# A gated graph layer's last stage: order of the gate products, the blend on VectorE, and the last two row tiles turned by feature halves

**Profiler page.** One profiled execution on the slowest core, in us unless ns is written; L12 is line 12 of the kernel. 1 busy time (PEld: TensorE's weight loads), 2 busy tenths in 40 slices (PEclk: granted clock), 3 DMA queues, 4 the chain that ended last, 5 costly groups with the idle time before them and its releaser, 6 DMA issues.

```text
span 391.4 us, 9211 instructions; the slowest of 8 cores (390.1 to 391.7 us)
## 1 busy us (share of the span) xinstructions
PE 373.8 (96%) x3312; PEld 327.7 (84%) x3312; DVE 300.8 (77%) x714; ACT 250.8 (64%) x516; POOL 92.2 (24%) x103
## 2 busy tenths in 40 slices
PE   7789999999999999999999999999999999999990
PEld 7669888888897877988889888997898988889990
DVE  4979999997567696658879959988677885355785
ACT  2899999997778588985789878954233143121330
POOL 2100152077700032048100340011850100101231
PEclk9999999999999999999999999999999999999996
DMA  6779788920000872042467730114200000000011
GB/s 168 235 178 201 203 188 195 208 49 2 3 2 13 193 173 55 2 98 93 93 148 172 157 109 2 57 29 131 86 2 0 3 0 2 0 0 2 3 54 54
DMA packets 16044, 32.86 MB, mean 84 GB/s; under 512 B 2816, under 2 KB 2816, under 8 KB 15488
## 3 DMA queue, kind: packets, MB, share of 16 engines
q1 hardware_dynamic: 16000, 32.28, 33.6%
HBM read 14.44 MB, written 1.05 MB: 40 GB/s over the span
## 4 chain that ended last, share of the span: by engine, by line
PE 85%; DVE 4%; DMA 3%; issue 3%; ACT 2%; SPq 1%; POOL 0%; DVEq 0%; ACTq 0%
PE all_turn_bank L934 15%; PE all_dense L317 9%; PE all_dense L319 9%; PE all_dense L318 9%; PE all_score_bank L927 8%; PE all_mix_bank L948 8%; PE all_bank L317 5%; PE all_bank L318 5%; PE all_bank L319 5%; PE all_bank L1198 4%; PE all_bank L1197 3%; DMA shared_adj_arrived<-adj 2%; PE all_dense L905 1%; DMA all_stack<-shared_parts 1%; PE all_bank L1201 1%
## 5 line engine op out<-in xcount | busy, mean ns | idle before, releaser
L1258 ACT ACTIVATE all_prob<-all_prob,all_low 128x512 f32<-128x512 f32 x128 | 91.5, 718 | 8.3 <-DVE all_low L1504 7.7
L934 PE MATMUL all_turn_bank<-shared_ident,all_prob 128*128 128x128 f32 x512 | 73.2, 274 | 0.7 <-ACT all_probT L1264 0.4
L934 PEld LDWEIGHTS all_turn_bank<-shared_ident,all_prob 128*128 128x128 f32 x512 | 59.4, 140 | 11.7 <-issue 3.7
L927 PE MATMUL all_score_bank<-all_stack 128*128 128x512 f32 x128 | 50.8, 444 | 0.8 <-DMA all_stack<-shared_parts 0.8
L1504 DVE CUSTOM_DVE_ANT_0 all_prob<-all_score_bank,shared_bias_arrived 128x512 f32<-128x512 f32 x64 | 42.5, 684 | 6.4 <-PE all_turn_bank L934 4.8
L1264 ACT ACTIVATE all_probT<-all_turn_bank 128x512 f32<-128x512 f32 x73 | 42.0, 591 | 7.3 <-PE all_turn_bank L934 7.0
L1504 DVE CUSTOM_DVE_ANT_0 all_prob<-all_score_bank,shared_no_edge 128x512 f32<-128x512 f32 x64 | 42.6, 683 | 1.7 <-PE all_score_bank L927 1.3
L1512 DVE COPY all_probT<-all_turn_bank 128x512 f32<-128x512 f32 x55 | 37.2, 683 | 3.0 <-PE all_turn_bank L934 2.9
L948 PE MATMUL all_mix_bank<-all_probT,all_value 128*32 128x128 f32 x1024 | 33.2, 275 | 0.0
L948 PEld LDWEIGHTS all_mix_bank<-all_probT,all_value 128*32 128x32 f32 x1024 | 26.4, 109 | 5.5 <-issue 5.1
L927 PEld LDWEIGHTS all_score_bank<-all_stack 128*128 128x128 f32 x128 | 21.8, 189 | 4.5 <-issue 2.0
(11 more groups left out here) (378 smaller groups left out, 1065.4 us busy)
## 6 DMA issues: line engine op xcount, KB each, us to landing
all_stack<-shared_parts SPq DMA_DIRECT2D x64, 128.0 KB, 2.4
all_stack<-shared_adj SPq DMA_DIRECT2D x48, 128.0 KB, 4.3
all_stack<-all_hidden SPq DMA_DIRECT2D x16, 128.0 KB, 5.6
shared_xres<-x SPq DMA_DIRECT2D x4, 256.0 KB, 6.9
shared_adj_arrived<-adj SPq DMA_DIRECT2D x2, 512.0 KB, 9.6
shared_gelu<-adj SPq DMA_DIRECT2D x2, 512.0 KB, 8.2
shared_w1l_arrived<-L_gnn_w SPq DMA_DIRECT2D x1, 1024.0 KB, 7.4
shared_w2l_arrived<-L_gnn_w SPq DMA_DIRECT2D x1, 1024.0 KB, 11.2
```

The lines of the kernel that those rows point to most:

```text
L927: pe.matmul(score_bank[:, n % SCORES], stack[b][:, 0, h, q * P:(q + 1) * P], stack[b][:, 1, h], start=True, stop=True).then_inc(scores, 1)
L934: mm = pe.transpose(turn_bank[:, n % 2, b * P:(b + 1) * P], prob[:, n % PROBS, b * P:(b + 1) * P], ident[:])
L1258: act.activation(prob[:, n % PROBS], prob[:, n % PROBS], ACT.Exp, bias=low[s][:, column(i, g):column(i, g) + 1], scale=-1.0, accum_out=tot ...
```

**Old kernel.**

- median of 3 timed runs: 414.2 us
- the 3 runs: 393.95, 414.2, 430.42 us
- the profiled execution: 393.66 us
- span of its slowest core (first to last instruction): 391.7 us
- spans of the 8 cores: 390.1 to 391.7 us
- mean granted TensorE clock of the cores: 0.990 to 0.994
- TensorE busy: 373.8 us, 96%
- VectorE, ScalarE, GpSimd busy: 300.8, 250.8, 92.2 us

**Task.**

```
labels = arange(1, 5)
mask   = (adj == label)                                   # one per label
weight = mask / (sum(mask) + 1e-8)
agg    = [weight_d @ hid for the 4 labels], concatenated
out    = relu(agg @ Wd.T + bd)
r = sigmoid(out @ Wri.T + bri + hid @ Wrh.T + brh)        # reset gate
z = sigmoid(out @ Wzi.T + bzi + hid @ Wzh.T + bzh)        # update gate
n = tanh(out @ Wni.T + bni + r * (hid @ Wnh.T + bnh))     # candidate
out = (1 - z) * n + z * hid
out = (out - mean(out)) / sqrt(var(out) + 1e-5) * gamma + beta
```

**Patch.**

1. The gate steps of a block come in the order reset gate, hidden candidate, input candidate, update gate. Banks 1, 2 and 3 and the waits on them change accordingly; the lists of TensorE, ScalarE and VectorE are reordered to match.
2. The blend is written n + z * (hid - n) and runs on VectorE alone: `end_change` makes hid - n, `end_keep` multiplies by z, `end_new` adds n. GpSimd's six `end_keep` steps are gone.
3. The last two row tiles of graph 1 are not turned by `end_turnn.1@1` (four transposes after all is blended) but by `end_turnlast.0@1` and `.1@1`, two transposes each, one step per feature half. Each half tile has its own bn_stats (`end_halfstats`, 128x128); `end_laststats` merges two halves per tile.
4. The inverse root of those two tiles is a Sqrt on ScalarE (`end_root`) and a reciprocal on VectorE (`end_lastrstd`) in place of GpSimd's power.
5. Graph 1's rows are stored by single tiles: four stores of 128 KB where there were two of 256 KB.

```diff
-            end_gate.11@1 end_turnn.0@1 end_gate.12@1 end_gate.13@1 end_gate.14@1 end_gate.15@1 end_turnn.1@1
+            end_gate.5@1 end_gate.6@1 end_turnn.1@0 end_gate.7@1 end_gate.8@1 end_gate.9@1 end_gate.10@1 end_turnn.0@1
+            end_gate.11@1 end_gate.12@1 end_gate.13@1 end_gate.14@1 end_gate.15@1 end_turnlast.0@1 end_turnlast.1@1
...
                     elif k == "end_store":
-                        end_finished.wait(sp, g, 2 * i + 2)
-                        sp.dma_start(out[g][:, 2 * i:2 * i + 2], end_rows_out[g][:, 2 * i:2 * i + 2]).then_inc(end_stored.of(g), 16)
+                        tiles = slice(i, i + 1) if g else slice(2 * i, 2 * i + 2)
+                        end_finished.wait(sp, g, tiles.stop)
+                        sp.dma_start(out[g][:, tiles], end_rows_out[g][:, tiles]).then_inc(end_stored.of(g), 16)
...
-                    elif k == "end_keep":
-                        end_gate_ready.wait(pool, g, 2 * i + 2)
-                        b, cols = tokens(g, i)
-                        pool.tensor_tensor(end_hid_t[g][:, b, cols], end_hid_t[g][:, b, cols], end_gate_z[g][:, b, cols], ALU.mult)\
-                            .then_inc(end_kept.of(g), 1)
...
-                        if i and n < 2:
-                            end_gate_ready.wait(pe, g, 2 * (i - 1) + n + 1)
-                        elif i and n == 2:
+                        if i and n == 0:
+                            end_gate_ready.wait(pe, g, 2 * i - 1)
+                        elif i and n == 1:
                             end_reset_done.wait(pe, g, i)
-                        elif i:
+                        elif i and n == 2:
                             end_cand_in.wait(pe, g, i)
-                        terms = (("ri", "rh"), ("zi", "zh"), ("nh",), ("ni",))[n]
+                        elif i:
+                            end_gate_ready.wait(pe, g, 2 * i)
+                        terms = (("ri", "rh"), ("nh",), ("ni",), ("zi", "zh"))[n]
...
+                    elif k == "end_turnlast":
+                        end_normed.wait(pe, 0, NT)
+                        end_normed.wait(pe, 1, NT + 2)
+                        end_blended.wait(pe, 1, CT + i + 1)
+                        for t in (2, 3):
+                            pe.transpose(end_last_rows(t)[:, i],
+                                         end_new_t[g][:, i, t * P:(t + 1) * P], ident[:]).then_inc(end_half_turned, 1)
...
+                    elif k == "end_root":
+                        act.wait_ge(end_last_stats, 2)
+                        act.activation(veps[g][:, 2:4], mean_var[g][:, 2:4, 1], ACT.Sqrt, bias=EPS).then_inc(end_root_done, 1)
...
                     elif k == "end_change":
                         end_cand_ready.wait(dve, g, i + 1)
-                        end_kept.wait(dve, g, i + 1)
                         b, cols = tokens(g, i)
-                        dve.scalar_tensor_tensor(out=end_gate_z[g][:, b, cols], in0=end_gate_z[g][:, b, cols], scalar=-1.0,
-                                                 in1=end_cand[g][:, b, cols], op0=ALU.add, op1=ALU.mult).then_inc(end_blended.of(g), 1)
+                        dve.tensor_tensor(end_hid_t[g][:, b, cols], end_hid_t[g][:, b, cols], end_cand[g][:, b, cols], ALU.subtract)\
+                            .then_inc(end_changed.of(g), 1)
+                    elif k == "end_keep":
+                        end_gate_ready.wait(dve, g, 2 * i + 2)
+                        end_changed.wait(dve, g, i + 1)
+                        b, cols = tokens(g, i)
+                        dve.tensor_tensor(end_hid_t[g][:, b, cols], end_hid_t[g][:, b, cols], end_gate_z[g][:, b, cols], ALU.mult)\
+                            .then_inc(end_kept.of(g), 1)
                     elif k == "end_new":
-                        end_blended.wait(dve, g, 2 * i + 1)
+                        end_kept.wait(dve, g, i + 1)
                         b, cols = tokens(g, i)
-                        dve.tensor_tensor(end_new_t[g][:, b, cols], end_hid_t[g][:, b, cols], end_gate_z[g][:, b, cols], ALU.subtract)\
+                        dve.tensor_tensor(end_new_t[g][:, b, cols], end_cand[g][:, b, cols], end_hid_t[g][:, b, cols], ALU.add)\
                             .then_inc(end_blended.of(g), 1)
...
+                    elif k == "end_halfstats":
+                        c, t = divmod(i, 2)
+                        end_stats_done.wait(dve, g, 3 * NT)
+                        dve.wait_ge(end_half_turned, i + 1)
+                        dve.bn_stats(stat[g][:, 2 * t + c], end_last_rows(2 + t)[:, c]).then_inc(end_half_stats, 1)
+                    elif k == "end_laststats":
+                        dve.wait_ge(end_half_stats, NT)
+                        for t in (2, 3):
+                            dve.bn_aggr(mean_var[g][:, t], stat[g][:, 2 * t - 4:2 * t - 2]).then_inc(end_last_stats, 1)
...
+                    elif k == "end_lastrstd":
+                        dve.wait_ge(end_root_done, 1)
+                        dve.reciprocal(rstd[g][:, 2:4], veps[g][:, 2:4]).then_inc(end_last_rstd, 1)
```

309 lines of the change are left out of this document (161 added, 148 removed).

**Forecast.** TensorE's queue was taken to bound the end until 382.30, then a 9.4 us tail of small steps. Tail -1.13, store -0.10 and queue +0.15 made -1.1 from 393.66: 392.6 us, likeliest 391.2 to 394.0, range up to 418.

**Outcome.** About level: a run takes 0.42% less time than it did.

The changed kernel is a little faster: its time is 0.9958 of that before, with a 95% interval of 0.9942 to 0.9974, which is 1.66 us less (1.0 to 2.3). The medians of 22 runs each are 395.24 us before and 393.03 us after; the 414.2 us shown ahead of the prediction was a median of three runs of which two were disturbed, and the ratios here leave such runs out. The medians alone differ by 2.2 us, which lies inside that interval too. By the measure of 2% this is no change. The profiled execution took 392.6 us, against 393.66 before.

What follows compares the result with a forecast made beforehand.

Steps and rivals of the forecast that it cites:

- Blend: After the last gate product: sigmoid, multiply at 0.42 us and new end at 383.67 instead of 384.18, a gain of 0.51.
- Halves: Last two tiles turned and measured by halves: merged statistics end at 384.93 instead of 385.93, gain so far 1.00 with the blend.
- Roots: Sqrt on ScalarE (0.25 us) and reciprocal on VectorE (0.17) replace GpSimd's power; last normalisation ends at 386.77 against 387.90.
- Tail in all: From the last gate product to the last normalisation, the blend, halves and roots together save 1.13 us.
- Table load: Sqrt's table load runs behind the last sigmoid, 382.76 to 384.05, hidden with 0.88 us of cover before the statistics.
- The rival of a hold behind the load: ScalarE held behind the table load to 385.33, giving 393.0 us; part of the table-load rival, chance 0.10.
- Store: Single-tile stores of 128 KB at the end: between -0.4 and +0.4 us, taken as -0.1.
- VectorE's queue: Added VectorE work leaves 0.1 to 0.4 us of slack; 0.15 us charged for the early turn and the final multiply.
- the first rival: VectorE becomes the bound and the gain is lost, 393.6 us; sign: VectorE busy over 98% from 370.6 to 382.8; chance 0.18.
- Ahead of 370 us: TensorE stays gap-free; the second graph's first gate wait, 0.21 us, is unchanged to 0.15 better, counted as nothing.

Runs made afterwards that it cites:

- blend_only: Changed kernel with the last two tiles turned, measured, rooted and stored as before; tail from last gate product to last normalisation 5.45 us, ratio 0.9974 against before.
- pool_multiply: Changed kernel with all six multiplies by z on GpSimd; tail from last gate product to last normalisation 5.10 us against 4.78 in the changed kernel.
- pool_root: Changed kernel with GpSimd's addition and power for the last two tiles instead of Sqrt and reciprocal; tail 5.13 us against 4.78 in the changed kernel.
- late_load: Changed kernel with a small unused sigmoid between statistics and Sqrt, so the table load cannot run ahead; tail 6.19 us against 4.78 in the changed kernel.
- the two pads: Changed kernel with three unused 128x256 VectorE multiplies ahead of the last change: tail 5.78 us; or ahead of block 1's change: first-to-last gate distance 19.70 us.

**Why the prediction was right or wrong, step by step.**

The forecast of 392.6 us equals the time of the profiled execution, and part of that is chance. The core shown after reached graph 0's turn 0.58 us later (324.33 for 323.75), so its span fell by 1.0 while the work behind the turn fell by 1.58. The forecast was 1.1; the change is worth 1.6 to 1.66.

- *Blend*: 0.51 forecast, 0.50 measured alone (blend_only) and 0.51 in the changed kernel. The multiply took the 0.42 that was assumed, and pool_multiply shows the price at the upper bound, +0.32.
- *Halves*: 0.49 forecast (1.00 less the blend), 0.38 measured (1.75 to 1.37). The turn ended 0.56 after the new and not 0.49, and from there the last pair of statistics and the merges took 0.81 and not 0.77. The pair itself came out as estimated, 0.49 (384.46 to 384.95) for 0.48, but by luck: the working says that the part which goes with the length should halve, and halving what lies above its own lower bound of 0.34 gives 0.55. The merges took 0.28 and a gap of 0.03 where 0.26 was added.
- *Roots*: 0.13 forecast, 0.29 measured (1.97 to 1.68), 0.35 by pool_root. The mis-sized term is the reciprocal: 0.17 + 0.03 in the sum, 0.07 in the chain, since its start overlaps the end of the centring. The other 0.03 is about the 0.04 by which the first centring starts (385.22) ahead of the end of the last merge (385.26). Sqrt took 0.20 where 0.25 was taken, and is covered either way.
- *Tail in all*: -1.13 forecast, -1.17 measured. Two errors of 0.11 and 0.16 us nearly cancel; the total doesn't vouch for the parts. Nor did I see that the halves depend on the new order: alone they give 0.11, and I had named the queue of VectorE only as a cost of the change.
- *Table load*: hidden, as forecast, with 1.03 us of cover where 0.88 was worked out. The rival of a hold behind the load is refuted by late_load.
- *Store*: -0.10 forecast, nothing that can be told from D measured.
- *VectorE's queue*: +0.15 charged; B shows none, 18.74 to 18.71. The slack of 0.1 to 0.4 us was put too high, it is 0 by the two pads, but the work fitted into it all the same. The sign named for the first rival, VectorE busy over 98%, did appear (11.34 of 11.45 us), and the gain was not lost. A busy share can't tell level from late; the idle time of TensorE can, and there was none.
- *Ahead of 370 us*: "0.15 better to unchanged: counted as nothing". This step failed. It was worth 0.37 us, nearly a quarter of the whole. In the list of before the last mean stands behind a reset that waits, and the changed lists take that reset out of its way; the earlier trace rows showed TensorE's wait, but I took its size from the idle column and then rounded it away.

Had these been right (no charge, no store, 0.37 for the wait), the sum would have been -1.13 - 0.37 = -1.5 us against the measured -1.60 in the distances. One more sum of the prediction doesn't come out: its terms on the low side (multiply 0.08, statistics 0.14, store 0.3, queue 0.15, runs 0.3) reach down to 391.6 us, and the range starts at 391.2. Nothing hangs on that end.

**What to carry to other kernels.**

Before a part of a change is counted as nothing, read the start-to-start spacing of the matmuls there against their usual step: idle time behind a modelled end understates a wait (0.21 for 0.37 here). An edit that lets work start earlier pays only if the consumer's queue is free at that time: the halves gave -0.16 us with other work queued ahead and +0.39 once that was moved. Where the time scatters more than the edit is worth, look in the trace for a stretch between two landmarks behind the last source of scatter; here it resolved 0.05 us when the timed ratio resolved 1.

**What the runs showed of the hardware.**

- An activation follows a table load at once: 0.01 us behind it before and 0.02 us in late_load; and a load with no wait of its own runs as soon as the sigmoid ahead of it is done, 382.98 to 384.26, whatever the function behind it waits for.
- Half bn_stats (128x128) cost 0.20 to 0.22 us in a row (four in 0.88) and 0.29 in the chain, whole ones (128x256) 0.76 the pair: cutting them in halves costs 0.12 us for two tiles.
- A reciprocal of two columns is 0.16 us by itself and 0.07 between two instructions that don't need it.
- On the eight cores of the changed kernel the 62.6 us of A, B and C together repeat within 0.1 us. Before, a single core took 0.46 us longer, all of it in one turn: its granted clock there was 0.50 and not 1.00, and four transposes took 1.09 us instead of 0.63. The other seven had been idle for the same 2.06 us and turned in 0.63 to 0.70, so the idle time alone doesn't tell which core is hit.
